# Attention on one core: five maxima moved behind a group's last product, and the single chunk of a group moved from its end to its front

## The diff under test

Three things are edited.

1. A group's units are one single chunk (0), then twelve pairs (1,2) to (23,24), in place of twelve pairs and a last single. ACT's waits for a free slot follow: chunk 0 waits for chunk 22 of the group before, chunk 1 for chunk 24, and each odd chunk from 3 on for the chunk three behind it.
2. Five maxima (`HEAD`) of group g+2 are done behind the product of chunk 24 of group g, for g = 0, 1 and 2; inside the groups 1, 2 and 3 then 20 instead of 25 maxima are spread over chunks 0 to 18. Group 0 keeps its 18, group 4 has none.
3. In p3 and p4, DVE's wait for `brow` moves from the start of the stage to the first addition of `brow`.

```diff
@@ stage_project, block.vector
-                if lift is not None:
-                    dve.wait_ge(s_lift, 16)
                 if norm:
                     norm_factors(dve, k, s_var, s_root)
...
                         dve.scalar_tensor_tensor(blk(qk, b), y[:, D:D + 2], 1.0, base[:], ALU.mult,
                                                  ALU.add).then_inc(s_q, 1)
+                        if b == 0 and lift is not None:
+                            dve.wait_ge(s_lift, 16)
                         dve.tensor_tensor(blk(k.h, b)[:, 0:D], y[:, 0:D], brow[:], ALU.add).then_inc(s_h, 1)
@@ stage_attention
-    AHEAD, LEAD, E_SLOTS, P_SLOTS = 19, 7, 2, 4
+    AHEAD, LEAD, HEAD, E_SLOTS, P_SLOTS = 19, 7, 5, 2, 4
...
+        def unit(g, c):
+            return g * UNITS + (c + 1) // 2
...
-            first = LEAD if g == 0 else 0
+            first = LEAD if g == 0 else HEAD
@@ block.scalar, body
-                        u = g * UNITS + c // 2
-                        if c % 2 == 0 and u >= E_SLOTS:
-                            behind = 2 * E_SLOTS if c else 2 * E_SLOTS - 1
-                            act.wait_ge(s_p, g * NB + (c - behind + 2))
+                        if c == 0 and not first:
+                            act.wait_ge(s_p, g * NB - 2)
+                        elif c == 1 and not first:
+                            act.wait_ge(s_p, g * NB)
+                        elif c % 2 and c >= 3:
+                            act.wait_ge(s_p, g * NB + (c - 2))
@@ block.vector, body
-                        if c % 2 == 0:
-                            many = min(2, NB - c)
-                            dve.wait_ge(s_e, g * NB + (c + many))
-                            x = e[:, m, 0, 0:many, :]
-                            dve.tensor_tensor(x, x, e[:, m, 1, 0:many, :], ALU.max).then_inc(s_x, 1)
+                        if c == 0 or c % 2:
+                            of = slice(0, 2) if c else slice(1, 2)
+                            dve.wait_ge(s_e, g * NB + (c + of.stop - of.start))
+                            x = e[:, m, 0, of, :]
+                            dve.tensor_tensor(x, x, e[:, m, 1, of, :], ALU.max).then_inc(s_x, 1)
...
                         if c == AHEAD + 2 and not last:
                             limits(g + 1)
+                        if c == NB - 1 and g + 2 < NG:
+                            for n in range(HEAD):
+                                greatest(g + 2, n)
```

More of the change, by code:

```diff
@@ L1317, in chunk @@
             return tile[0:P, c // GB, :, (c % GB) * P:(c % GB + 1) * P]
+        def unit(g, c):
+            return g * UNITS + (c + 1) // 2
         def e_slot(g, c):
-            return (g * UNITS + c // 2) % E_SLOTS
+            return unit(g, c) % E_SLOTS
         def p_slot(g, c):
@@ L1398, in body @@
                     for c in range(NB):
-                        u = g * UNITS + c // 2
-                        if c % 2 == 0 and u >= E_SLOTS:
-                            behind = 2 * E_SLOTS if c else 2 * E_SLOTS - 1
-                            act.wait_ge(s_p, g * NB + (c - behind + 2))
+                        if c == 0 and not first:
[4 more added lines that the diff above has]
+                            act.wait_ge(s_p, g * NB + (c - 2))
                         m = e_slot(g, c)
-                        act.activation(e[:, m, 0, c % 2, :], rrow[:, 0].rearrange("p j n -> p (j n)"), ACT.Exp,
+                        act.activation(e[:, m, 0, (c + 1) % 2, :], rrow[:, 0].rearrange("p j n -> p (j n)"), ACT.Exp,
                                        bias=k.q[:, c:c + 1])
-                        act.activation(e[:, m, 1, c % 2, :], rrow[:, 1].rearrange("p j n -> p (j n)"), ACT.Exp,
+                        act.activation(e[:, m, 1, (c + 1) % 2, :], rrow[:, 1].rearrange("p j n -> p (j n)"), ACT.Exp,
                                        bias=k.q_slope[:, c:c + 1]).then_inc(s_e, 1)
@@ L1522, in body @@
                             dve.wait_ge(s_pv, g * NB + (c - P_SLOTS + 1))
-                        dve.wait_ge(s_x, g * UNITS + (c // 2 + 1))
-                        dve.scalar_tensor_tensor(p[:, p_slot(g, c)], e[:, m, 0, c % 2, :].rearrange("p (j n) -> p j n", j=GB), 1.0,
+                        dve.wait_ge(s_x, unit(g, c) + 1)
+                        dve.scalar_tensor_tensor(p[:, p_slot(g, c)], e[:, m, 0, (c + 1) % 2, :].rearrange("p (j n) -> p j n", j=GB), 1.0,
                                                  chunk(counts, c), ALU.min, ALU.mult).then_inc(s_p, 1)
```

## What the kernel has to compute

```
e  = leaky_relu(q[src] + k[dst], 0.2)
m  = segment_max(e, dst);  ex = exp(e - m[dst])
out = segment_sum(h[src] * ex / segment_sum(ex, dst)[dst], dst)
```

## Where the time went without the edit

| | |
|---|---|
| three timed runs | 3102.06, 3100.56, 3095.55 us; median 3100.56 us |
| the profiled execution | 3094.22 us, its span 3092.6 us |
| PE, PEld, DVE, ACT busy | 2788.0, 1908.0, 2390.3, 1517.0 us (90%, 62%, 77%, 49%) |
| mean granted TensorE clock | 0.964 of full |
| attentions t1, t3, t4 | from about 1290, 2365 and 2739 us of the span on, some 340, 325 and 353 us each |

### One profiled run, no edit

The page is one execution under the profiler, slowest core; times in us unless marked ns, Lnnn a source line. Parts: engine busy times, 40 slices in busy tenths (PEclk is TensorE's granted clock), DMA queues, the critical chain, the costliest instruction groups (busy, mean ns, idle before and its releaser), DMA issues. The chain is left out here.

```text
span 3092.6 us, 53372 instructions
## 1 busy us (share of the span) xinstructions
PE 2788.0 (90%) x14076; PEld 1908.0 (62%) x14077; DVE 2390.3 (77%) x5676; ACT 1517.0 (49%) x2965; POOL 144.6 (5%) x230
## 2 busy tenths in 40 slices
PE   4999999997999999698998979999977999879887
PEld 2444444444666666477775646667655877767776
DVE  5888999996556555889975758787768898598886
ACT  1555566664111111455573225666645665545557
POOL 0011112222000000000000001000000000000001
PEclk9999999998999999799998989999988999999999
DMA  2233334446333332534205521000005442144321
GB/s 71 55 93 95 115 115 126 139 143 207 120 124 115 124 125 83 166 125 125 83 22 183 188 57 21 0 0 0 0 12 177 125 125 73 61 159 125 115 63 52
DMA packets 191898, 302.16 MB, mean 98 GB/s; under 512 B 32457, under 2 KB 168032, under 8 KB 191782
## 3 DMA queue, kind: packets, MB, share of 16 engines
q1 hardware_dynamic: 175814, 249.40, 26.1%
q0 software_dynamic: 15968, 51.37, 4.7%
HBM read 252.70 MB, written 47.98 MB: 97 GB/s over the span
## 5 line engine op out<-in xcount | busy, mean ns | idle before, releaser
L1577 PE MATMUL ps<-h_att,t_p 125*125 125x257 f32 x3750 | 862.3, 389 | 89.4 <-DVE t_p L1524 59.4
L1577 PEld LDWEIGHTS ps<-h_att,t_p 125*125 125x125 f32 x3750 | 706.0, 191 | 238.0 <-DVE t_p L1524 100.1
L1404 ACT ACTIVATE t_e<-t_rrow,q 125x625 f32<-125x625 f32 x375 | 303.9, 810 | 250.4 <-DVE t_p L1524 247.7
L1513 DVE TENSOR_TENSOR t_e<-t_e 125x1250 f32<-125x1250 f32 (+1 forms) x195 | 274.1, 1406 | 82.0 <-ACT t_e L1406 80.6
L1524 DVE SCALAR_TENSOR_TENSOR t_p<-t_e,m_counts 125x625 f32<-125x625 f32 x375 | 298.5, 806 | 23.1 <-PE ps L1577 9.9
L1406 ACT ACTIVATE t_e<-t_rrow,q_slope 125x625 f32<-125x625 f32 x375 | 300.8, 802 | 0.0
L922 PE MATMUL ps<-parts_a,a_ring 125*125 125x512 f16 x1250 | 280.0, 381 | 17.9 <-DVE a_ring L1033 16.9
L554 PE MATMUL ps<-marks,low_hot 125*128 125x504 f16 x1524 | 282.6, 315 | 6.7 <-DVE marks L430 6.5
L430 DVE TENSOR_SCALAR marks<-t_iota,begin,key 125x1050 f16<-125x1050 uint16 x508 | 279.7, 551 | 0.0
L561 PE MATMUL ps<-r_e,dst_hot 125*42 125x257 f32 x1016 | 272.9, 391 | 0.0
L1437 DVE SCALAR_TENSOR_TENSOR m_qmax<-m_masks,q,m_qmax 125x625 f32<-125x625 bf16 x288 | 249.7, 867 | 3.7
(11 more groups left out here) (292 smaller groups left out, 4182.8 us busy)
## 6 DMA issues: line engine op xcount, KB each, us to landing
a_ring<-a_dram SPq DMA_DIRECT2D x100, 781.2 KB, 4.3
m_masks<-m_dram SPq DMA_DIRECT2D x75, 781.2 KB, 6.0
m_counts<-a_dram SPq DMA_DIRECT2D x75, 781.2 KB, 4.6
ea<-in_eaT SPq DMA_DIRECT2D x255, 125.0 KB, 2.1
a_dram<-a_out POOLq DMA_DIRECT2D x25, 781.2 KB, 3.9
m_dram<-m_out POOLq DMA_DIRECT2D x25, 781.2 KB, 4.2
gi_staged<-in_L_gnn_w SPq DMA_DIRECT2D x10, 512.0 KB, 5.6
xs<-in_x POOLq DMA_DIRECT2D x1, 3125.0 KB, 35.0
```

The costliest lines, as they stand in the source:

```text
L1404: act.activation(e[:, m, 0, c % 2, :], rrow[:, 0].rearrange("p j n -> p (j n)"), ACT.Exp, bias=k.q[:, c:c + 1])
L1513: dve.tensor_tensor(x, x, e[:, m, 1, 0:many, :], ALU.max).then_inc(s_x, 1)
L1577: mm = pe.matmul(k.ps[0:P, j, 0:D + 1], p[:, p_slot(g, c), j, :], k.h[:, c, :], start=(c == 0), stop=(c == NB - 1))
```

## Forecast, written ahead of the run

The prediction took DVE, feeding PE in the attentions, as the bound. 43.2 + 4.5 - 3.3 + 8.5 = 53 us saved gave 3041 for the profiled execution, 3047 for the median, range 3035 to 3063.

## Timing with the edit

Run time went down by 1.8%.

The changed kernel takes 3042.93 us (median of four runs, 3042.48 to 3045.13) against 3099.28 of the kernel before (four runs, 3095.55 to 3102.06). The ratio is 0.982, with a 95% interval of 0.9803 to 0.9837. The two profiled executions differ by 51.7 us (3094.22 and 3042.48; spans 3092.6 and 3040.9, mean clock 0.964 in both). The forecast saving was 53, to 3047 for the median. The medians differ by 56.4, as the profiled execution of before lies 5.1 under its median and that of after 0.45.

A forecast was written before the change was run, and what follows sets the result against it.

The forecast's parts named there:

- Step 1: Group boundary: DVE's idle hides most of the five maxima, first larger-of-two at 11.0, `take` at 15.4; gain 0.
- Step 2: Inner groups 1 to 3: less DVE work saves 5.7 us six times (t1, t4), 3.0 three times (t3); 43.2.
- Step 3: Group 0: fewer exponentials to wait for let PE start earlier, 1.5 us in each of three attentions; gain 4.5.
- Step 4: Last groups: PE restarts 0.5 us later, ACT's work moves in t1 and t4; loss 0.9 + 0.5 + 1.9 = 3.3.
- Step 5: Start of p3 and p4: moving DVE's wait for `brow` gains 5.0 and 3.5 us; 8.5 in all.
- PE is the bound: Inner groups: PE needs what its busy time says, giving 35 us instead of 43; 3061 us, chance 0.14.
- The late mask: p3 and p4: the first mask comes so late that the moved wait gives nothing; 3055.5 us, chance 0.06.
- The five maxima hold up the boundary: Boundaries: each of nine would pay 4.5 us with nothing back inside; 3131 us, slower, chance 0.03.
- DVE and PE stall each other: Inner groups: at nearly the same pace each delays the other, inner gain lost; 3095.5 us, chance 0.04.

The follow-up runs named there:

- units_only: The changed kernel without the five maxima behind the last product and with the wait for `brow` back in its place; 3087.06 us, ratio 0.9965.
- head3: The changed kernel with three instead of five maxima behind the last product (`HEAD` = 3); 3059.46 us, ratio 0.9874.
- small_maxima: The changed kernel with most of DVE's maxima work removed from group 2 on, leaving out most of `qmax`; 3024.38 us, ratio 0.9763.
- take_first_factors: The changed kernel with `take` ahead of pair (1,2), last group's variances behind chunk 6 and factors behind chunk 10; 3032.84 us, ratio 0.9786.
- take_first: The changed kernel with chunk 1's maximum and `take` done ahead of the larger-of-two of pair (1,2); 3039.0 us, ratio 0.9811.
- head8: The changed kernel with eight instead of five maxima behind the last product (`HEAD` = 8); 3062.69 us, ratio 0.9889.

## Review

### Why the prediction was right, step by step

Terms of the sum against the two profiled executions, from PE's restarts and turns:

| step | forecast | measured |
|---|---|---|
| 1, the boundary | 0 | 0.2 over nine |
| 2, inner groups | 43.2 | 45.0 |
| 3, group 0 | 4.5 | 4.65 |
| 4, last groups | -3.3 | -3.5 |
| 5, `brow` | 8.5 | 7.9 |
| stages ahead of t1 | 0 | -2.5 |
| sum | 53 | 51.7 |

The terms of the boundary, of t1 and t4 inside and of group 0 came out. That the whole came so close has a share of luck: t3 gave 2.2 more than forecast, the stages ahead of t1 2.5 less, and the errors within step 4 cancelled.

**Step 1** gave the right times (first start forecast at 11.0, `take` at 15.4). Its reason for `take` was half of the truth: ACT would have held it at 15.29 in any case, as `units_only` and `head3` show.

**Step 2.** t1 and t4 gained 5.6 for each group up to the turn, forecast 5.7; inner groups are 62.67 and 63.39 against 62.6 and 63.3. DVE stays the bound, and by more than "barely": `small_maxima` puts PE's own group 2.4 to 3.9 lower. The term of t3 was mis-sized: 3.0 three times, measured 4.79, 3.23 and 3.23. I had laid a lasting clock loss of 1.9 on PE's floor; the trace has a short fall of the clock, which costs 1.56, in two of the groups and none in the third.

**Step 3** summed right, but unevenly: 1.03, 2.19 and 1.43, as in t1 and t4 the earlier start (2.1 and 2.2) was partly given back while the group ran. In t3 the start came 1.4 earlier, and the clock, low at the restart in both, rose 3.0 us behind it instead of 5.9.

**Step 4** has the right sum with wrong parts, which is luck. PE restarts 0.47 later, as forecast (0.5). The losses are 0.3, 2.15 and 1.08, forecast 0.9, 0.5 and 1.9. In t4 ACT's wait ahead of the first normalisation grew from 2.22 to 2.89:

```profile
2985.49 0.22 ACT L1384 ACTIVATE rstd<-rstd 125x20 f32<-125x20 f32 x1 [0.67 <-DVE rstd L1501]
...
2992.85 1.09 ACT L1390 ACTIVATE xs<-xs,t_shift,rstd 125x256 f32<-125x256 f32 x2 [2.89 <-DVE t_shift L1509]
```

That normalisation starts 0.9 later behind the turn than before, not 1.8; `take_first_factors` shows that this wait lies on the path of these groups. The loss of t3 has a cause that no step had: from 1.0 us behind its restart the clock was at the low level for 3.4 us, which this group did not have before. In `take_first`, where the clock stayed up, the matmuls of this group took 54.44 again.

```profile
2601.80:2606.00 4.20, 4.20 (x12) 3.42 (x13) 2.46 (x3) 4.20 (x9) 0.00 (x0) 0.61 0.02 4
2606.00:2657.89 51.89, 51.89 (x239) 44.46 (x238) 31.44 (x32) 27.73 (x38) 0.00 (x0) 1.00 0.00 0
```

**Step 5.** Counted from the last matmul of the attention ahead to the turn, p3 (with the GIN stage) gave 5.23 for 5.0, and p4 gave 2.64 for 3.5: `brow` landed later than `qk` was ready, as forecast, but PE was still at the low level (clock 0.50 from 2668 to 2670) when the next block came, and DVE waited 0.78 for it (2670.40 above). Before, DVE had no wait there.

**The rivals.** *PE is the bound* holds for t3 alone, and at a lower floor than its busy time told. *The late mask* is real with 0.15 and 0.23 us. *The five maxima hold up the boundary* did not come about with five, but its point exists: in `head8`, with the idle time used up, each boundary restarts 2.25 later, and the kernel is 20 us slower than with five (and still below the kernel before). *DVE and PE stall each other* is refuted: in t3 PE reaches its own pace, and in t1 and t4 DVE is busy for 61.3 of 63 us.

The medians differ by 4.7 us more than the profiled executions. The 2.5 that the profiled execution after lost ahead of t1, in stages that the change does not touch, may be part of that: in the ten profiled executions of this document t1's first turn lies anywhere from 1290.8 to 1296.6. The cause was not followed up.

### What to carry to other kernels

An engine that sets the pace and yet idles once in each round, because of a chain through others, has free room about as long as that idle time: put work of the next round there, count it in instructions, and stop where the step that releases the next round (here `take`) would come later. Before moving the first step behind it earlier, ask what its second and third neighbours wait for; here ACT's exponentials for the next pair would have held `take` at 15.29 instead of 15.35. And a gain at a boundary need not shorten the round: in `take_first` PE started earlier by 1.1 us, which shortened the groups of t3, where PE sets the pace, and not those of t1 and t4, where DVE does.

### What the runs showed of the hardware

After a stop of PE the granted clock fell to its low level (1.2 GHz) at part of the restarts, and how often went with the length of the stop. Of the nine restarts of groups 1 to 3 in the three attentions, none had a fall in `take_first` (stops of 1.4 to 1.7 us), five had one in `small_maxima` (2.1 to 2.2), six after the change (2.7 to 2.8), and all nine in `head8` (5.0). A fall lasted 3.4 us after the change and 6.8 us in `head8`. The stop alone does not decide: with the same stop of 1.9 us, t3's last restart fell after the change and in `head3`, and not in `units_only`, `small_maxima` and `head8`. What does was not settled. A fall of 3.4 us cost 1.56 us where PE set the pace (45.12 against 43.56), and nothing in the inner groups of t4, where DVE did (63.38 us with a fall, 63.39 without).
